# First row's LoRA change added on VectorE, W0's loads moved forward in the SyncE queue, and some splits of low parts in other places

## The edit

Row 0's delta is no longer added by an accumulating transfer but by a VectorE addition, which has a semaphore of its own; the other rows are counted one lower. In the SyncE queue the fourth row's trip to DRAM (`rows_away(3)`) goes behind W0's loads. On GpSimd all eight diagonal additions on W0 stand ahead of row 5's accumulating transfer, which waits in the same queue; row 1's transfer goes behind a diagonal addition on W2. ScalarE evacuates pass 8 ahead of normalising row 5. VectorE's splits of W2's low parts, one addition of a delta, and one transposition move by a few operations. TensorE makes row 3's delta two tiles later in pass 4.

```diff
+        def wait_added(eng, n):
+            if n:
+                eng.wait_ge(v_ready, 16 * n)
+            else:
+                eng.wait_ge(v0_ready, 1)
@@ sync
             rows_away(2)
-            rows_away(3)
             rows_back(1)
             for k in range(KT):
                 wait_used(sp, KT, k)
                 sp.dma_start(w0_raw[:, k, 0:D], W0[k * P:(k + 1) * P, :]).then_inc(w0_in[k], 16)
                 sp.dma_start(w0_raw[:, k, D:C_A], B0[k * P:(k + 1) * P, :]).then_inc(w0_in[k], 16)
+            rows_away(3)
@@ gpsimd (eye_delta and, on ScalarE, normalise now call wait_added)
-            add_delta(0)
-            add_delta(1)
             eye_delta(0)
             eye_w2(3)
+            add_delta(1)
...
-            for k in range(3):
+            for k in range(KT):
                 eye_w0(k)
             add_delta(5)
-            for k in range(3, KT):
-                eye_w0(k)
@@ scalar
+            out_g(7)
             normalise(5)
-            out_g(7)
@@ vector
             w2_low(2)
+            dve.wait_ge(w1_in[0], 16)
+            dve.wait_ge(ld_ready, 1)
+            dve.tensor_tensor(row(0), row(0), ldelta[0][:], ALU.add).then_inc(v0_ready, 1)
             split_b2()
...
             quantise(1, 0)
+            finish_w1(0)
+            quantise(1, 1)
             w2_low(4)
-            finish_w1(0)
-            quantise(1, 1, 2, 3)
-            quantise(1, 4, 5, 6)
+            quantise(1, 2, 3, 4, 5)
+            w2_low(5)
+            quantise(1, 6)
             quantise(2, 0)
-            w2_low(5)
...
             w1_low(0)
-            turn_w1(1)
             dve.wait_ge(acc_free, 2 + B2_PASS + 1)
             dve.wait_ge(acc_part, B2_PASS + 1)
             add_bp(slice(R, 2 * R), B2_PASS % 2, slice(R, 2 * R), C_LOW2)
+            turn_w1(1)
@@ tensor
-            DELTA_AT = {(1, 3): 0, (1, 6): 1, (4, 0): 3, (5, 3): 4, (9, 6): 6, (11, 0): 7}
+            DELTA_AT = {(1, 3): 0, (1, 6): 1, (4, 2): 3, (5, 3): 4, (9, 6): 6, (11, 0): 7}
```

More of the change, by code:

```diff
@@ L359, in build @@
         ld_eye = sem("ld_eye")
-        v_ready = sem("v_ready")
+        v_ready, v0_ready = sem("v_ready"), sem("v0_ready")
         n_ready = sem("n_ready")
@@ L628, in eye_delta @@
             def eye_delta(n):
-                pool.wait_ge(v_ready, 16 * (n + 1))
+                wait_added(pool, n)
                 at = ldelta[n % 2][:, n * P:(n + 1) * P]
@@ L807, in normalise @@
             def normalise(n):
-                act.wait_ge(v_ready, 16 * (n + 1))
+                wait_added(act, n)
                 act.wait_ge(tables, 1)
```

## The program it belongs to

```python
x = x + (x @ W0.T + 0.5 * (x @ A0[lab0]) @ B0.T)
# layer 1: ternary-like codebook quantisation of the weight
delta = 0.5 * (B1 @ A1)                               # 1024 x 1024
wg = (W1 + delta).reshape(1024, 8, 128)
normalized = wg / exp(scale_log)
w_q = cb[searchsorted(thresholds, normalized)] * exp(scale_log)
x = x + x @ (w_q.reshape(1024, 1024) + delta).T
x = x + (x @ W2.T + 0.5 * (x @ A2[lab2]) @ B2.T)
# layer 3: router with top-2 softmax gates over 8 experts of rank 16
logits = x @ Wr.T + 5 * one_hot(lab7)
gates = scatter(softmax(top2(logits)))
x = x + x @ W3.T + 2 * einsum('bter,bte,eor->bto', x @ A3.T, gates, B3)
```

## Where the time went without the edit

| what | value |
|---|---|
| profiled execution | 596.15 us |
| its span in the profile | 594.4 us |
| TensorE matmul busy | 583.0 us (98%) |
| VectorE busy | 438.5 us (74%) |
| ScalarE busy | 255.3 us (43%) |
| GpSimd busy | 122.7 us (21%) |
| mean granted clock of TensorE | 0.997 |
| from 20 to 260 us: a W0 row, issue to landing (median) | 5.7 us |
| from 20 to 260 us: a B0 row, issue to landing (median) | 7.0 us |

### Its profile

One profiled execution on the slowest core, in us unless ns is written; L12 is line 12 of the kernel. 1 busy time (PEld: TensorE's weight loads), 2 busy tenths in 40 slices (PEclk: granted clock), 3 DMA queues, 4 the chain that ended last, 5 costly groups with the idle time before them and its releaser, 6 DMA issues.

```text
span 594.4 us, 9199 instructions
## 1 busy us (share of the span) xinstructions
PE 583.0 (98%) x3104; PEld 518.9 (87%) x3104; DVE 438.5 (74%) x808; ACT 255.3 (43%) x546; POOL 122.7 (21%) x139
## 2 busy tenths in 40 slices
PE   7999999997999999999999999999999999999998
PEld 6899899997999999999887888788888888888887
DVE  3665899889899865897787899957474747474744
ACT  4524443536633436535465477333333333333331
POOL 3103011107011000335334012041303131313110
PEclk9999999998999999999999999999999999999999
DMA  8965337348137000000244000123121313131301
GB/s 247 225 184 137 101 82 208 72 130 304 47 97 143 9 1 0 1 1 2 25 78 84 1 0 2 54 88 98 44 78 65 95 46 101 40 96 45 106 0 72
DMA packets 62467, 47.68 MB, mean 80 GB/s; under 512 B 26533, under 2 KB 54437, under 8 KB 62437
## 3 DMA queue, kind: packets, MB, share of 16 engines
q1 hardware_dynamic: 61284, 43.08, 25.8%
q0 software_dynamic: 1152, 4.19, 3.9%
HBM read 31.53 MB, written 11.53 MB: 72 GB/s over the span
## 4 chain that ended last, share of the span: by engine, by line
PE 70%; DVE 16%; SPq 6%; DMA 3%; ACT 3%; issue 2%; POOL 0%; DVEq 0%; ACTq 0%; POOLq 0%
PE acc L1973 39%; PE acc L1830 15%; PE aux L1973 5%; PE acc L2094 4%; DVE q L1333 2%; DVE qtmp L1333 2%; DVE qtmp L1331 2%; PE acc L2096 2%; DVE q L1331 2%; ACT a_t L804 2%; SPq L476 1%; DMA w_raw<-in_L_cond_lora_B_w_dram 1%; PE acc L2102 1%; PE acc L2103 1%; DMA a_t<-ldelta 1%
## 5 line engine op out<-in xcount | busy, mean ns | idle before, releaser
L1830 PE MATMUL acc<-hg_hi,w_hi 128*128 128x352 f32 (+1 forms) x376 | 86.0, 336 | 4.9 <-DVE hg_lo L1373 3.5
L1973 PE MATMUL acc<-b_hi,g_lo 128*128 128x512 f32 (+1 forms) x266 | 88.9, 389 | 0.1
L1973 PE MATMUL acc<-t_hi,g_lo 128*128 128x512 f32 x256 | 87.6, 400 | 0.0
L1830 PE MATMUL acc<-hg_lo,w_hi 128*128 128x352 f32 (+1 forms) x376 | 84.7, 332 | 0.0
L1830 PE MATMUL acc<-hg_hi,w_lo 128*128 128x352 f32 (+1 forms) x376 | 84.5, 332 | 0.0
L1830 PEld LDWEIGHTS acc<-hg_hi,w_hi 128*128 128x128 f32 x376 | 65.8, 190 | 7.5 <-issue 3.1
L690 POOL TENSOR_TENSOR xr<-xr 128x512 f32<-128x512 f32 x32 | 41.2, 1307 | 144.8 <-DVE g_lo L1547 143.4
L1830 PEld LDWEIGHTS acc<-hg_lo,w_hi 128*128 128x128 f32 x376 | 66.4, 189 | 0.0
L1830 PEld LDWEIGHTS acc<-hg_hi,w_lo 128*128 128x128 f32 x376 | 66.3, 189 | 0.0
L1973 PEld LDWEIGHTS acc<-b_hi,g_lo 128*128 128x128 f32 x266 | 49.6, 188 | 11.1 <-DVE part L1718 0.5
L1973 PEld LDWEIGHTS acc<-t_hi,g_lo 128*128 128x128 f32 x256 | 48.1, 188 | 11.9 <-DVE g_lo L1520 0.3
(11 more groups left out here) (310 smaller groups left out, 1209.8 us busy)
## 6 DMA issues: line engine op xcount, KB each, us to landing
out_dram<-part SPq DMA_DIRECT2D x31, 256.0 KB, 2.8
x_st<-in_x_dram SPq DMA_DIRECT2D x60, 128.0 KB, 2.8
g<-in_L_cond_W_dram SPq DMA_DIRECT2D x8, 512.0 KB, 6.5
a_t<-in_L_cond_weight_dram SPq DMA_DIRECT2D x8, 512.0 KB, 6.2
a_t<-ldelta POOLq DMA_DIRECT2D x8, 512.0 KB, 5.3
w_raw<-in_L_cond_weight_dram SPq DMA_DIRECT2D x8, 512.0 KB, 5.7
w_st<-in_L_cond_W_dram SPq DMA_DIRECT2D x7, 512.0 KB, 6.5
w_rows<-a_t SPq DMA_DIRECT2D x24, 128.0 KB, 2.4
```

Source lines behind the costliest of these rows:

```text
L1830: last = pe.matmul(acc[0:a.shape[-1], slot, bank * BANK:bank * BANK + c1 - c0], a[:, k, :], b[:, k, c0:c1], start=(at == 0 and n == 0), st ...
L1973: last = pe.matmul(dst, p, q, start=start and n == 0, stop=stop and n == 2, skip_group_check=True)
```

## Forecast, written ahead of the run

TensorE, busy 98% of the span, bounds the kernel; waits of 2.80 + 0.66 + 1.5 + 0.47 + 0.37, about 5.8 us, go: 591.1 - 5.8 + 0.3 gives about 585.5 us, 584.2 to 588.8 in 8 cases of 10.

## Timing with the edit

Faster: a run takes 0.92% less time than it did.

The changed kernel took 588.25 us (median of 6 executions, 587.71 to 588.50). The kernel before took 592.76 us beside it (6 executions, 590.94 to 595.59). The ratio is 0.9908, with a 95% interval from 0.9882 to 0.9935: about 5.5 us less (0.0092 x 592.76; the interval reaches from 3.9 to 7.0). One execution of a kernel further down (the addition on VectorE alone) took 708.24 us at a mean granted clock of 0.754 and is left out of medians and ratios.

The account below looks back on a forecast made before the run.

Parts of the forecast that it names:

- the largest at pass 9: At pass 9's start TensorE waits 2.80 us for the low part of W0's first tile and 0.66 us for a later one.
- the two small ones: TensorE waits of 0.47 and 0.37 us, for a late W2 low part and a late copy of a delta.
- the chain's 4 to 5 us: Row 0's addition on VectorE, some 1.2 us in place of the transfer, starts VectorE's chain 4 to 5 us earlier.
- the base: The time of the kernel before, 591.1 us, from which the prediction subtracted its waits.
- about 0.3 left over: The 0.3 us added back in the sum; the prediction's text leaves 0.5 us of waits, from W0's rows and VectorE's other work.
- the slow stretch: Behind pass 9's wait, TensorE's matmuls from 139.31 to 142.85 come back slowly, costing about 1.5 us more.
- The way to the other side: Later row 3 trip and row 5 transfer: W1 low-part waits lose over 5.8 us, near 593 us; over 1% slower: 0.05.

## Looking back

### Why the prediction was right on the cause and low on the time

The main cause of the 0.92%: before the change TensorE ran dry where pass 9 begins to use W0's table, because W0 was loaded late and VectorE split it into low parts later still. In two profiles of the kernel before, ScalarE had the first high part of W0 ready 0.6 and 0.2 us after pass 8 had ended, VectorE began the low parts 1.4 and 2.2 us after that end, and TensorE waited 3.5 and 4.0 us in pass 9. With the whole change the high part was ready 6.0 us and VectorE began 3.25 us before that end, and TensorE waited about 0.2 us. Between the two profiled executions this stretch won 5.2 us (36.27 against 31.04 us from row 5's delta to row 6's). Five profiles of kernels with parts of the change lie between, and the wait falls from each to the next as VectorE's lead grows.

**Where the time could be won: right.** The prediction said that TensorE, busy for 98% of the span, could win only its waits in the first 150 us, the largest at pass 9. All of the waits that it named are gone. For the two small ones, 0.84 us in its sum, that is not shown to be the change's doing: they come from the W2 passes before 95 us, and with the W0 orders alone (W0's loads, GpSimd's additions on W0 and pass 8's evacuation moved ahead), a kernel whose program is the old one up to there, they were absent as well.

**What brings VectorE and W0 there earlier: right, and the chain's 4 to 5 us were 5.1.** The first comparison came 5.1 us earlier (51.33 to 46.19 us), the last addition to the fourth row 5.5 us (124.50 to 119.00). How much of that the addition itself gives varies: over the transfer the first comparison began at 51.33, 50.59 and 48.20 in three profiles of the same program. W0's first load went out 11.0 us ahead of the end of pass 8 instead of 8.3. But the prediction did not see how far the parts stand in for one another. With the addition on VectorE alone the kernel took 0.9971 of the time before, with only the W0 orders 0.9962, with all but the W0 orders 0.992, with all but the addition 0.9934. No single part is enough, and neither of the two is indispensable for the larger share; the last two intervals (0.9876 to 0.9965 and 0.9914 to 0.9953) reach into that of the whole change (0.9882 to 0.9935), so the times do not settle what either adds to the rest. In the profiles, one of each, TensorE's waits in pass 9 differ: 1.0 us without the W0 orders, 2.9 without the addition, 0.2 with all. Either part alone brought W0's first load forward (to 122.29 and 123.26 us, from 128.04); what was left was VectorE, which comes to its operations in the order of its program. With the addition alone it stood idle for 1.86 us at a transposition, until a row was back from DRAM, and so lost part of the head start before it came to W0. With the transposition put behind another operation as well, that wait was 0.49 us and the ratio 0.9947. With the W0 orders alone the fourth tile's high part was ready at 135.7 us, and VectorE, after a comparison and a sum for another row, came to it at 139.28.

**The time: 585.5 us predicted, 588.25 measured; the base was low, and the small waits are not in every execution.** The prediction took 5.8 us of waits, less about 0.3 left over, from 591.1 us. The ratio says 5.5 us, so the gain as such was sized well. That the two agree to a tenth is luck: the interval reaches from 3.9 to 7.0 us, and the medians lie 4.5 us apart. Of the 2.7 us between forecast and result, 1.7 are the base and 1.0 is that difference.
- The base was low. The 591.08 us were a median of three; with three more executions the median was 592.76, and none of 52 later executions of the kernel before was under 591.79.
- The waits were read from one execution of 596.15 us and taken off the lower median, as if every execution had them. They differ. The two small waits that the prediction had put at 0.84 us were gone in a second profile of the same kernel, which had 0.26 us at another place (0.24 us there in the first profile, not in the sum); from row 2's delta to row 4's the same program took 33.87, 32.87 and 32.00 us in three profiles. The waits of pass 9 with the slow stretch, about 5.0 us in the sum, were 5.2 between the profiles, so that term was right for such an execution. The slow stretch behind the wait (1.5 us in the sum) comes with a lowered clock: 0.54 granted for 3.4 us in the second profile. Yet of the 42 later executions that ran as the comparison, 12 had a mean granted clock of 1.000, with a median of 592.4 us, against 593.3 and 595.0 at means of 0.997 and 0.994. Between the two profiled executions the gain was 7.9 us, between the medians 4.5.

The Trainium skill, "TensorE: Matmul & The Clock Gate", section "What's actually happening", says that the array's clock has two levels, 1.2 and 2.4 GHz, and that the point where it rises varies from run to run. The traces agree on the levels: in the first profile of the kernel before the clock is 1.00 (2.4 GHz) ahead of the wait and 0.50 (1.2 GHz) from 139.40 to 142.80 us behind it, and 0.54 over the same stretch of the second. How the point of the rise varies, no run here shows; the fall varied, as the mean was under 1.000 in 39 of the 52 executions.

**The way to the other side: did not come.** The prediction named TensorE waiting for W1's low parts in later passes, because the fourth row's trip and row 5's transfer go later. TensorE was busy for 87.00 of 87.00 us behind pass 9's delta both before (152 to 239 us) and after (144 to 231 us).

What stays open: which of the smaller moves (W2's low parts, row 3's delta two tiles later, the early last addition to row 0, GpSimd's order in the W2 passes) make the rest of the step from the addition with the transposition (0.9947) to all but the W0 orders (0.992). The intervals of these two overlap (0.993 to 0.9965, 0.9876 to 0.9965). Nor was it tried whether the comparison that stands between VectorE's third and fourth split of W0 could go behind that split.

### What to carry to other kernels

When the busiest engine waits for one operand, compare the time at which the engine that makes it comes to the task with the time at which its inputs are there; if the inputs lie ready, look back along that engine's own program for idle time and for work that can go behind. Read a gain off a profile only against that profile's own execution time, not against the median of other executions: the waits of one execution may be longer than usual, and a second profile of the same kernel tells which of them are always there. Measure parts of a change one by one before one of them is called the cause, since several may lengthen the same lead.

### What the hardware showed that was not expected

- The granted clock did not follow the length of the wait alone. With the W0 orders alone it fell to 0.53 (141.5 to 145.0 us) behind a wait of 1.75 us. With the addition alone it stayed at 1.00 behind waits of 0.82 and 1.65 us, and with all but the addition the execution's mean was 1.0 with waits of 1.27 and 1.65 us.
- All executions of the three kernels with the most parts of the change (all of it, all but the W0 orders, all but the addition; 18 together) had a mean granted clock of at least 0.999. Of the kernel before it was 13 of 52, with the W0 orders alone 5 of 10. With the addition alone it was 5 of 9, with the transposition put off as well 7 of 10. This does not follow the waits in order: all but the addition had 2.92 us of them in its one profile and never a fallen clock, the W0 orders alone 1.75 us and a fallen clock in half of the executions.
- The way of row 0 from the end of its delta's copy to the start of its division by the scale took 7.0 us over the accumulating transfer (41.87 to 48.84), 6.5 in a second profile of the same kernel, 6.4 with all but the addition and 5.9 with the W0 orders alone; over VectorE it took 2.6 us (41.11 to 43.70), and 3.0, 3.7 and 3.8 in the three other profiles that have it. The Trainium skill, "DMA: Bandwidth & Descriptors", section "Anatomy of one DMA — SWDGE (gpsimd) path", gives 2.0 us and the bytes at 436 GB/s for a transfer that GpSimd issues. For 512 KB that makes an estimate of 3.2 us. The accumulating transfers of the kernel before took 5.3 us from issue to landing (median of 8), so the measurement does not agree, and it decides.
